# Argument copies of the last layer's four ffn units by transfers inside SBUF

**Profile.** The page is one execution under the profiler, slowest core; times in us unless marked ns, Lnnn a source line. Parts: engine busy times, 40 slices in busy tenths (PEclk is TensorE's granted clock), DMA queues, the critical chain, the costliest instruction groups (busy, mean ns, idle before and its releaser), DMA issues.

```text
span 146.8 us, 3401 instructions; the slowest of 8 cores (145.0 to 146.8 us)
## 1 busy us (share of the span) xinstructions
PE 126.8 (86%) x1423; PEld 68.1 (46%) x1423; DVE 85.9 (59%) x197; ACT 71.6 (49%) x144; POOL 33.5 (23%) x48
## 2 busy tenths in 40 slices
PE   6985898997979699999989599998998897885791
PEld 4554676663334344454458474244354573322240
DVE  5399903349500576859753516835947835777951
ACT  4648830355364798758654457423007209915300
POOL 8619500000000000000016003404544006940300
PEclk9999999999999999999999999999999999999999
DMA  4799930000000000000000000000000000282001
GB/s 120 165 270 294 336 106 4 4 0 4 0 4 0 0 0 0 0 0 4 0 0 4 0 4 0 0 4 0 0 0 0 4 2 0 59 147 71 4 0 55
DMA packets 4510, 6.13 MB, mean 42 GB/s; under 512 B 768, under 2 KB 3344, under 8 KB 4496
## 3 DMA queue, kind: packets, MB, share of 16 engines
q1 hardware_dynamic: 4320, 5.91, 14.8%
q10 hardware_dynamic: 176, 0.02, 0.1%
HBM read 5.52 MB, written 0.40 MB: 40 GB/s over the span
## 4 chain that ended last, share of the span: by engine, by line
PE 57%; DVE 22%; ACT 7%; issue 4%; DMA 4%; SPq 2%; POOL 1%; DVEq 0%; ACTq 0%
PE psum L707 23%; DVE reached L1295 4%; PE psum L525 4%; DVE near_products L1229 3%; PE psum L926 3%; DMA weighted<-scratch 3%; PE psum L786 2%; PE psum L645 2%; PE psum L537 2%; PE psum L531 2%; SPq L431 2%; PE psum L875 2%; DMA qk_weights<-qk 1%; POOL weighted L494 1%; DVE weighted L1265 1%
## 5 line engine op out<-in xcount | busy, mean ns | idle before, releaser
L707 PE MATMUL psum<-keys_and_wv_then_pairs,w_w 128*64 128x392 f32 (+4 forms) x144 | 25.5, 506 | 1.3 <-DVE keys_and_wv_then_pairs L1147 1.1
L707 PEld LDWEIGHTS psum<-keys_and_wv_then_pairs,w_w 128*64 128x64 f32 x144 | 11.6, 135 | 14.5 <-issue 11.6
L926 PE MATMUL psum<-reached,act_tables 128*32 128x392 f16 (+2 forms) x288 | 14.4, 308 | 4.2 <-DVE reached L1295 4.1
L470 POOL COPY map_c<-keys_and_wv_then_pairs 32x392 f32<-32x392 f32 (+1 forms) x8 | 3.0, 371 | 60.3 <-DVE keys_and_wv_then_pairs L1184 59.8
L537 PE MATMUL psum<-idle_zeros 128*128 128x256 bf16 x91 | 14.5, 296 | 1.0 <-DVE table_warmer L1012 1.0
L537 PEld LDWEIGHTS psum<-idle_zeros 128*128 128x128 bf16 x91 | 8.3, 105 | 5.7 <-issue 3.1
L926 PEld LDWEIGHTS psum<-reached,act_tables 128*32 128x32 f16 x288 | 5.8, 95 | 10.8 <-DVE reached L1295 6.8
L707 PE MATMUL psum<-keys_and_wv_then_pairs,w_dw 128*64 128x336 f32 (+2 forms) x48 | 8.6, 506 | 2.2 <-DVE keys_and_wv_then_pairs L1118 1.1
L1540 ACT ACTIVATE argument<-psum,vectors 128x392 f16<-128x392 f32 (+2 forms) x6 | 3.0, 532 | 14.8 <-PE psum L896 8.5
L504 POOL TENSOR_SCALAR above_first_break<-argument 128x392 f16<-128x392 f16 (+2 forms) x6 | 7.0, 1186 | 12.7 <-ACT argument L1540 12.7
L1170 DVE TENSOR_SCALAR keys_and_wv_then_pairs<-psum,vectors 64x392 f32<-64x392 f32 (+5 forms) x15 | 8.2, 548 | 2.3 <-PE psum L707 2.2
(11 more groups left out here) (196 smaller groups left out, 231.2 us busy)
## 6 DMA issues: line engine op xcount, KB each, us to landing
weighted<-scratch SPq DMA_DIRECT2D x8, 98.0 KB, 3.2
w_l<-pack_l SPq DMA_DIRECT2D x1, 576.0 KB, 10.0
w_dw<-pack_dw SPq DMA_DIRECT2D x2, 256.0 KB, 9.4
w_gate<-pack_gate SPq DMA_DIRECT2D x1, 464.0 KB, 8.6
x_windows<-xw SPq DMA_DIRECT2D x2, 196.0 KB, 2.8
x_parity<-xp SPq DMA_DIRECT2D x1, 392.0 KB, 5.5
near_products<-xq SPq DMA_DIRECT2D x1, 392.0 KB, 7.3
w_w<-pack_w SPq DMA_DIRECT2D x2, 192.0 KB, 9.1
```

The lines of the kernel that those rows point to most:

```text
L707: mm = nc.tensor.matmul(psum[MAIN[h], bk, 0:n * SIDE], w[:, x, h, :], maps[h][:, span(h, first, n, entries), x:x + SIDE], start=(x == 0 an ...
L926: mm = nc.tensor.matmul(psum[32 * j:32 * j + 32, bk, 0:n], tab[:, coef, s, :], masks[:, u % 2, s, j, 0:n], start=(s == 0), stop=(coef == 0 ...
```

**Timings so far.**

- time, median of 3 runs: 149.0 us (148.62 to 149.08)
- the profiled execution: 148.92 us, span 146.8 us
- spans of the cores: 145.0 to 146.8 us
- TensorE busy: 126.8 us (86%)
- VectorE busy: 85.9 us (59%)
- ScalarE busy: 71.6 us (49%)
- GpSimd busy: 33.5 us (23%)
- chain that ended last: TensorE 57%, VectorE 22%, ScalarE 7%, DMA 4%, the issuing of SyncE 2%

**Task.**

```python
def wsilu(x):
    xh = x.astype(jnp.float16)
    idx = jnp.clip(jnp.searchsorted(_BK, xh, side='left') - 1, 0, 15)     # 17 breaks
    quad = _A[idx] * xh * xh + _B[idx] * xh + _C[idx]
    return jnp.where(xh < _BK[0], 0.0, jnp.where(xh >= _BK[-1], xh, quad))

h = conv1x1(x, dc0_w, dc0_b)
h = wsilu(h)
h = depthwise3x3(h, dc2_w, dc2_b)
h = conv1x1(h, dc3_w, dc3_b)
out = h + x
f = wsilu(conv1x1(out, ffn0_w, ffn0_b))      # 32 -> 128 channels
f1, f2 = jnp.split(f, 2, axis=1)
f = conv1x1(f1 + f2, ffn2_w, ffn2_b)
out = (f + out + x) * quant_step
```

**Patch.** All four ffn units get their copies from transfers that SyncE issues, straight from `xh` to the copies' buffers in SBUF: four transfers for each unit, each from 32 partitions (one pixel parity) to 128 partitions. The scratch tensor goes. TensorE's copying matmuls, ScalarE's casts and VectorE's casts remain for units 0 and 1 alone. Partition order in the copies changes from break-major to channel-major, so the tables, thresholds and the copying matrix are permuted on the host. ScalarE makes the arguments of all four units ahead of the first signs.

```diff
-DMA_REP = FIRST_F + 2
-SHARED_REP = FIRST_F + 1
+DMA_REP = FIRST_F + 0
+SHARED_REP = FIRST_F
...
             for u in range(DMA_REP, UNITS):
                 sp.wait_ge(S["xh_ready"], u + 1)
-                sp.dma_start(d["scratch"][u - DMA_REP], xh[:, u, :]).then_inc(S[f"scr{u - DMA_REP}"], 16)
-            for n in range(UNITS - DMA_REP):
-                sp.wait_ge(S[f"scr{n}"], 16)
-                for g in range(4):
-                    sp.dma_start(xrep_dma[n][32 * g:32 * g + 32],
-                                 d["scratch"][n].rearrange("(j c) n -> c j n", j=4)).then_inc(S[f"rep_in{n}"], 16)
+                for j in range(4):
+                    sp.dma_start(xrep_dma[u - DMA_REP][:, j, :],
+                                 xh[32 * j:32 * j + 32, u, :].unsqueeze(1).to_broadcast([32, 4, CW])
+                                 ).then_inc(S[f"rep_in{u - DMA_REP}"], 16)
...
-            copies(FIRST_F)
             argument(FIRST_F + 2)
...
-            copy_in(FIRST_F)
             make_masks(FIRST_F)
...
             argument_out(FIRST_F + 1)
-            copies_out(FIRST_F)
             argument_out(FIRST_F + 2)
+            argument_out(FIRST_F + 3)
             signs(FIRST_F)
-            argument_out(FIRST_F + 3)
...
-                          + [np.repeat(thr[4 * n:4 * n + 4], CH) for n in range(THR_SETS)], 1)
+                          + [np.tile(thr[4 * n:4 * n + 4], CH) for n in range(THR_SETS)], 1)
...
-    tab = np.zeros((4, CH, 3, THR_SETS, CH), np.float16)
+    tab = np.zeros((CH, 4, 3, THR_SETS, CH), np.float16)
...
-            tab[n % 4, range(CH), c, n // 4, range(CH)] = steps[c, n]
+            tab[range(CH), n % 4, c, n // 4, range(CH)] = steps[c, n]
...
-    fix = np.concatenate([np.eye(128, dtype=np.float16), np.tile(np.eye(CH, dtype=np.float16), (4, 4))], 1)
+    fix = np.concatenate([np.eye(128, dtype=np.float16), np.tile(np.repeat(np.eye(CH, dtype=np.float16), 4, 1), (4, 1))], 1)
```

More of the change, by code:

```diff
@@ L402, in program @@
             bc_mm wv_ready pair_ready v_mm mixed
-            h_mm xh_ready scr0 scr1 rep_in0 rep_in1 rep_mm rep_act rep_dve mask_set sign_set above a_mm t1_ready b_mm t3_ready c_mm f_ready
+            h_mm xh_ready rep_in0 rep_in1 rep_in2 rep_in3 rep_mm rep_act rep_dve mask_set sign_set above a_mm t1_ready b_mm t3_ready c_mm f_ready
             d2_mm x4_ready pair_f f2_mm sum1 sum2 y_done out_done""".split()
@@ L1766 @@
     d["out"] = nc.dram_tensor("out", (128, CW), F32, kind="ExternalOutput").ap()
-    d["scratch"] = nc.dram_tensor("scratch", (UNITS - DMA_REP, 128, CW), F16, kind="Internal").ap()
     program(nc, d)
```

**Estimate beforehand.** The last layer's ffn units were taken to run on VectorE's pace, its masks and short steps alternating with TensorE. Terms +3.0 - 1.6 - 0.4 = +1.0 us gave about 150.0; with risks named, 150.3 us was predicted, range 149.0 to 152.2.

**Outcome.** New time over old: 1.0094, so slower.

The changed kernel takes 150.45 us at the median (150.04 to 150.69), against 149.0 us for the kernel before (one more execution of that kernel fell into a slower state of the chip, at 161.23 us, and is left out): a ratio of 1.0094 with a 95% interval of 1.0062 to 1.0125, so it is slower by 1.4 us. The profiled execution of the changed kernel took 150.04 us, with a span of 148.0 us.

A forecast was written before the change was run, and what follows sets the result against it.

The forecast's parts named there:

- a forecast of 3.0: Start of unit 2: masks begin near 126.7 instead of 123.69, 3.0 us later, waiting for transfers.
- four issues of 0.43 us and a landing of 3.2 us: Unit 2's copies: fourth issue leaves about 123.5 us; 98 KB transfers took 2.5 to 3.9 us to land, median 3.2.
- the forecast's way to a faster kernel: Unit 2: transfer inside SBUF lands in about 1.5 us, masks start near 125.1, total about 148.4 us; faster 0.12.
- a landing slowed by reading the source four times over: Unit 2's transfers: 32 source partitions read four times over could slow the landing, a risk towards slower; no size given.
- all sixteen issues: Transfers of units 2 to 5: issues need about 7.7 us, so units 3 to 5 should land ahead of their masks.
- The stall of unit 4: VectorE before unit 4's masks: the 1.57 us stall goes with the scratch round trip, counted as -1.6 us.
- the 0.4 of the forecast: Unit 3's masks, clear of GpSimd: may save an estimated 0.4 us more.
- The clock's fall: TensorE, standing some 3 us around 124 to 126: lower clock could lengthen steps in unit 2, perhaps 3, by 1 to 2 us.
- The forecast's total of +1.3: Whole kernel: 150.3 us predicted; the listed terms alone sum to +1.0 us, about 150.0.
- the 0.3 by which the forecast lay above its sum: Whole kernel: terms gave about 150.0 us, 150.3 was predicted; clock and slowed-landing risks were named beside the sum.

**Why the prediction was right, and which of its terms were off.**

The forecast was 150.3 us, slower; the kernel took 150.45 us, 0.94% more than before (interval 0.62% to 1.25%).

**Main cause: a transfer was put in front of work that had no slack.** Unit 2 opens the sequence of the four ffn units, and three engines used to make its copies in 1.6 us. By transfers they take 4.5 us, from the first issue at 122.18 us to the masks at 126.66. Now its masks begin 6.39 us after the first argument matmul where they began at 3.52, on every core within 0.05 us: 2.87 us later, against a forecast of 3.0. With the transfers inside SBUF kept for units 4 and 5 alone, and the engines' copies back for units 2 and 3, the kernel took 147.84 us (ratio 0.9917 to the kernel before, 1.0094 for the full change). Giving unit 2 alone back was not enough (150.23 us), as unit 3's transfers then had no slack either, and on seven of eight cores they landed late, while an instruction packet was under way on the DMA engines.

**The size of that term was right by two errors that cancel.** The forecast took four issues of 0.43 us and a landing of 3.2 us, from transfers out of HBM. Issues from SBUF with this pattern took 0.6 us each, so the fourth left at 124.11 and not near 123.5, and it landed in 2.46 us. The sum came to 126.66 against 126.7; that it fits so well is luck. A landing in 1.5 us, the forecast's way to a faster kernel, did not come, and neither did a landing slowed by reading the source four times over: it is the issue that is longer. Likewise all sixteen issues took 10.97 us and not 7.7; this cost nothing, since VectorE waited for no later unit.

**The stall of unit 4 went, as forecast, but it wasn't the price of the round trip alone.** The 1.57 us that VectorE stood before unit 4 were forecast to be saved, and were. In the kernel before, the cores differ: unit 4's masks begin from 11.03 us after the first argument matmul (no stall) to 12.68. Two things make up this difference of 1.65 us: one slow issue, 0.87 us on the core without a stall and 1.72 on the slowest, at the time at which a single 0.02 MB instruction packet is under way on a DMA engine, and the landing of unit 4's fourth reload, 2.92 us after its issue and 3.73. Why that landing is longer was not tested. On the core without a stall the reload landed just 0.1 us ahead of the masks, so the round trip left no slack for either. With direct transfers for units 4 and 5 alone all cores stand at 11.02 to 11.03, with the slow issue still there but nobody waiting for it.

**The steps between the masks of units 2 and 4 shortened by 0.92 us, more than the 0.4 of the forecast, and on the slowest core the clock took that back.** At full clock the two stretches between the masks of units 2, 3 and 4 are 3.31 and 3.27 us, on a core of the run with three large matmuls added on TensorE; without a stall they were 3.72 and 3.78 with the engines' copies. The kernel before, on its slowest core:

```profile
125.80 1.52 ACT L1553 CAST argument_copies<-psum 128x784 f16<-128x784 f32 x2
...
126.70 0.57 DVE L1301 SCALAR_TENSOR_TENSOR a_times_x<-psum,argument 128x392 f16<-128x392 f32 x1 [0.62 <-PE psum L926]
...
127.42 2.20 DVE L1295 TENSOR_SCALAR reached<-argument_copies,vectors 128x1568 f16<-128x1568 f16 x3
```

The forecast's term is unit 3's masks, clear of GpSimd: they fell from 2.20 us to 1.70, so it is 0.50 and not 0.4. Two more terms were not forecast. Unit 2's masks fell from 2.38 us to 2.19, with GpSimd busy beside them in both kernels. And unit 3's masks no longer wait for ScalarE's casts of their copies, which ended at 127.32 us: they began 0.72 us after the start of VectorE's step before them, and begin 0.48 us after it now. That GpSimd is the reason for the 0.50 is borne out by the run with unit 2 alone given back to the engines: there unit 3's masks took 2.40 us on a core on which GpSimd was busy beside them all the time, and 1.70 on a core on which they began at 129.69 us, when GpSimd had ended at 129.63.

**The clock's fall was named as a risk and happened; its price was 0.3 us on most cores and 1.07 on the slowest.** On the slowest core TensorE stood from 123.2 to 127.4 us, and its granted clock was 0.50, the lower of its two levels, from 126 until about 133. The forecast said 1 to 2 us, if it fell. With TensorE kept busy by three large matmuls over most of that gap, the cores on which the clock stayed full ended after 23.73 us. In the changed kernel six cores end after 24.0 and two after 24.69 and 24.80. The difference lies in which matmuls met the low clock. On the six it ended between 130.4 and 131.6 us and lengthened one of VectorE's waits for TensorE, in unit 2, from 0.62 us to 0.95. On the two it lasted over unit 3's matmuls, to 132.6 and 132.8, and lengthened the wait there too, from 0.15 us to 0.82 and 0.93. Since the slowest core sets the time, the 1.07 us count.

The Trainium skill, in "TensorE: Matmul & The Clock Gate" (What's actually happening), says that the gate passes either half or all of the clock, and that activity releases it. The trace agrees: whole stretches of the changed kernel are at 0.50 or at 1.00, and on the slowest core the fall comes at 126.0 us, in the 4.3 us in which TensorE had no matmul (on the other cores between 125.7 and 128.2 us, at the latest 0.3 us after its matmuls began again).

The whole sum on the slowest cores, from the timelines: +2.87 (late start) - 1.65 (stall gone: 5.43 before against 3.78 without one) - 0.92 (shorter stretches at full clock) + 1.07 (lower clock: 24.80 against 23.73) = +1.37 us; measured are 24.80 - 23.42 = 1.38. The forecast's total of +1.3 came as near as it did by luck once more: the shorter stretches gave 0.5 us more than forecast, and the clock took 0.8 more than the 0.3 by which the forecast lay above its sum. The size of each piece is read from one profile per run, and no run kept all cores at full clock with unit 2 starting at 6.4 us; but VectorE's waits for TensorE, read in the changed kernel itself, give the clock the same share.

**What to carry to other kernels.**

A transfer that replaces engine work is worth what it frees only where it can be issued well before its consumer. Here eight direct transfers behind 7 us of other work gained 1.0 us, and eight more in front of waiting engines lost 2.6 (150.45 against 147.84). Before moving a copy to DMA, count the serial issues and one landing from the moment its source is ready, and compare this with the start of its consumer, unit by unit. A stall that differs from core to core is a sign that something other than the data's own path sets it.

The Trainium skill, in "DMA: Bandwidth & Descriptors" (Rules for kernel authors), advises to issue a DMA early, compute, and wait late. These runs agree: the same transfers gain for units 4 and 5 and lose for units 2 and 3.

**What the runs showed of the hardware that was not expected.**

One instruction packet of 0.02 MB takes 0.9 to 2.3 us on one DMA engine. On every core of all six profiles the one slow issue overlaps it in time, and transfers in flight then land late: a 98 KB transfer that lands in 2.4 us took up to 4.9 us, and an issue of 0.6 us up to 2.7. That the packet is what holds them up is an inference from this. In five of the six profiles it starts 0.8 to 2.0 us after unit 2's first matmul with the table of steps: near 126 us where the engines make unit 2's copies, near 129 where transfers do, and at 128.6 to 130.3 with three large matmuls added to that (12 matmul and weight-load instructions). With 36 small matmuls added (72 instructions) it came 4.1 to 5.3 us ahead of that matmul, at 123 to 124.5. Only TensorE's instructions differ between that run and the changed kernel, so TensorE's stream is probably the one being fetched; the trace names only the queue, and what sets the moment is open.

The Trainium skill, in "Runtime: NRT & Kernel Launch" (Instruction fetch mechanics), says that a sequencer fetches its instructions in blocks of 16 KiB over a DMA queue of its own while it runs, at a cost that is mostly hidden. The size agrees with the 0.02 MB packet; the cost was not hidden here when a transfer had no slack: in the kernel before, 0.85 us of the difference between the stalled core and the core without a stall is the slow issue at the time of the packet.

Issue, not bandwidth, seems to have paced the transfers inside SBUF: at some 0.6 us per 98 KB they moved about 157 GB/s with the DMA engines busy 61 to 66% of the time, and the first issue, with no other transfer ahead of it, took 0.63 us too.

With three large matmuls added, the same schedule let the clock fall on three cores and not on five, in one execution, and on the three it fell 0.8 to 2.1 us after TensorE's matmuls had begun again. What decides it is open.
